# Two adapter layers on eight cores: the transfers of the adapter ids move to ScalarE's queue, the gather of the up rows moves behind the second product, and the start's rounding order and zero matmuls change

## The diff under test

The two small transfers of ids go from SyncE's queue to the front of ScalarE's. The gather of the up rows waits for `product_done` 2, that is for the end of early(1). ScalarE rounds the second x part ahead of the A0 columns, and the down columns of layer 0 ahead of the third x part; VectorE's rests follow, with the row numbers of the up gather behind the first down rest, and the diagonal of chunk 1 ahead of the second down rest. The zero matmuls go from 27 + (0, 3, 2, 6) to 26 + (0, 3, 4, 2).

```diff
-WARM_UP = 27
-
-FILL = [0, 3, 2, 6]
+WARM_UP = 26
+
+FILL = [0, 3, 4, 2]
@@ block.sync
-            sp.dma_start(ids[:].rearrange("p a b -> p (a b)"), ids_in).then_inc(ids_landed, 16)
             sp.dma_start(first_raw[:], w_t[early_chunk(0)]).then_inc(first_landed, 16)
             load_x(0, 0)
             load_x(0, 1)
-            sp.dma_start(ids_up1[:].rearrange("p a b -> p (a b)"), ids_in[HALF:P]).then_inc(ids_up1_landed, 16)
-
             sp.wait_ge(gather_issued, 1)
@@ block.scalar
+            act.dma_start(ids[:].rearrange("p a b -> p (a b)"), ids_in).then_inc(ids_landed, 16)
+            act.dma_start(ids_up1[:].rearrange("p a b -> p (a b)"), ids_in[HALF:P]).then_inc(ids_up1_landed, 16)
             act.wait_ge(warm_set, 1)
             nc.scalar.copy(warm[:, 1:2], warm[:, 0:1])
             round_first()
             round_a11(0)
+            round_a11(1)
             round_A0(0)
-            for u in range(1, UNITS):
-                round_a11(u)
             round_down(0)
+            round_a11(2)
+            round_a11(3)
             round_down(1)
@@ block.vector
             rest_first()
             rest_a11(0)
             rest_A0(0)
+            rest_a11(1)
+            rest_down(0)
             dve.wait_ge(ids_up1_landed, 16)
             (rows_up1: two operations)
-            for u in range(1, UNITS):
-                rest_a11(u)
-            rest_down(0)
+            rest_a11(2)
+            rest_a11(3)
+            add_diagonal(1)
             rest_down(1)
-            add_diagonal(1)
             rest_w1_half()
@@ block.gpsimd
             pool.wait_ge(rows_up1_ready, 1)
+            pool.wait_ge(product_done, 2)
             pool.indirect_dma_start(up_raw[HALF:P], None, up_in,
                                     bass.IndirectOffsetOnAxis(ap=rows_up1[:, 1:2], axis=0)
                                     ).then_inc(up1_landed, 16)
```

## The program it belongs to

```python
def layer0(x, A, B, ids):                 # rank 16, scaling 1
    Bx = einsum('bni,bri->bnr', x, B[ids])
    return einsum('bnr,bor->bno', Bx, A[ids])
def layer1(x, weight, bias, a, b, scales, ids):
    base = einsum('bsi,oi->bso', x, weight) + bias
    low = einsum('bsi,bri->bsr', x, a[ids])
    return base + scales[ids][:, None, None] * einsum('bsr,bor->bso', low, b[ids])
x = x + layer0(x, A, B, ids0)             # x: 8 x 512 x 2048 f32, 64 adapters
x = x + layer1(x, W, bias, a, b, scales, ids1)   # W: 2048 x 2048 f32, 8 adapters
```

## Baseline

| what | value |
|---|---|
| time, median of 3 runs | 200.85 us (200.41 to 201.63) |
| the profiled execution: its time, its span | 199.56 us, 197.8 us |
| spans of the 8 cores | 196.5 to 197.8 us |
| TensorE busy, VectorE, ScalarE | 192.5, 138.6, 104.1 us |
| TensorE's waits over the span | 1.5 us (zeros), 0.9 us (xa rest), 0.2 us (w_ops rest) |
| TensorE's granted clock | 1.0 from 0 to 50 us |
| moved at 5-10, 10-15, 15-20, 20-25, 25-30 us | 269, 300, 223, 289, 320 GB/s |
| SyncE issues ids, first weights, first two x transfers | 0.75, 1.20, 1.66 us |
| rest of w1's first half starts (VectorE) | 17.59 us |
| rest of chunk 4 starts, takes | 26.82 us, 1.23 us |

### Its profile

How to read it: one execution, slowest core, us unless ns; L and a number is a source line. 1 busy time by engine, 2 the same in 40 slices (tenths; PEclk the granted TensorE clock), 3 DMA queues, 4 the chain that set the end, 5 groups by cost and what they waited for, 6 DMA issues and landing times.

```text
span 197.8 us, 3735 instructions; the slowest of 8 cores (196.5 to 197.8 us)
## 1 busy us (share of the span) xinstructions
PE 192.5 (97%) x1497; PEld 188.2 (95%) x1497; DVE 138.6 (70%) x174; ACT 104.1 (53%) x175; POOL 24.8 (13%) x39
## 2 busy tenths in 40 slices
PE   7989999999999999999999999999999999999994
PEld 5769999999999999999999999999999999999994
DVE  1346487868999779979789774875865776764411
ACT  2346585479654976865273652562562562563210
POOL 4120000311150301002030010010020020020000
PEclk9999999999999999999999999999999999999999
DMA  3999999999989783755289089099079089253102
GB/s 62 272 301 227 282 324 304 316 317 276 313 294 204 170 246 148 219 150 89 56 253 243 0 225 277 7 228 263 16 209 283 17 199 257 92 96 80 53 3 80
DMA packets 18545, 36.83 MB, mean 186 GB/s; under 512 B 1984, under 2 KB 12224, under 8 KB 18464
## 3 DMA queue, kind: packets, MB, share of 16 engines
q1 hardware_dynamic: 16128, 30.43, 50.7%
q0 software_dynamic: 2400, 6.16, 17.1%
HBM read 32.39 MB, written 4.19 MB: 185 GB/s over the span
## 4 chain that ended last, share of the span: by engine, by line
PE 86%; DMA 9%; SPq 1%; DVE 1%; ACT 1%; POOL 1%; issue 0%; ACTq 0%
PE bank L1075 27%; PE bank L1077 26%; PE bank L1079 26%; DMA w_raw<-w_t 8%; PE bank L1090 2%; PE bank L1147 1%; PE bank L1149 1%; DMA ids<-ids_in 1%; SPq L355 1%; DVE w_ops L772 1%; POOL adp L1037 1%; PE bank L1137 1%; ACT w_ops L491 1%; SPq L350 0%; PE bank L1155 0%
## 5 line engine op out<-in xcount | busy, mean ns | idle before, releaser
L1075 PE MATMUL bank<-xa,w_ops 128*128 128x272 f32 (+1 forms) x152 | 44.3, 291 | 0.2 <-DVE w_ops L772 0.2
L1079 PE MATMUL bank<-xa,w_ops 128*128 128x272 f32 (+1 forms) x152 | 43.7, 287 | 0.0
L1077 PE MATMUL bank<-xa,w_ops 128*128 128x272 f32 (+1 forms) x152 | 43.6, 287 | 0.0
L1075 PE MATMUL bank<-xs,w_ops 128*128 128x272 f32 (+1 forms) x112 | 32.2, 287 | 0.0
L1079 PE MATMUL bank<-xs,w_ops 128*128 128x272 f32 (+1 forms) x112 | 32.0, 286 | 0.0
L1077 PE MATMUL bank<-xs,w_ops 128*128 128x272 f32 (+1 forms) x112 | 32.0, 286 | 0.0
L1075 PEld LDWEIGHTS bank<-xa,w_ops 128*128 128x128 f32 x152 | 28.6, 188 | 0.7 <-DVE w_ops L772 0.4
L1077 PEld LDWEIGHTS bank<-xa,w_ops 128*128 128x128 f32 x152 | 28.8, 190 | 0.0
L1079 PEld LDWEIGHTS bank<-xa,w_ops 128*128 128x128 f32 x152 | 28.6, 188 | 0.0
L772 DVE TENSOR_TENSOR w_ops<-w_raw,w_ops 128x1024 fp32r<-128x1024 f32 (+1 forms) x18 | 21.0, 1172 | 6.7 <-ACT w_ops L491 4.3
L1077 PEld LDWEIGHTS bank<-xs,w_ops 128*128 128x128 f32 x112 | 21.3, 190 | 0.0
(11 more groups left out here) (141 smaller groups left out, 443.6 us busy)
## 6 DMA issues: line engine op xcount, KB each, us to landing
w_raw<-w_t SPq DMA_DIRECT2D x24, 512.0 KB, 8.3
quads<-w_t SPq DMA_DIRECT2D x12, 512.0 KB, 8.3
x_raw<-x_t SPq DMA_DIRECT2D x16, 256.0 KB, 8.9
out_t<-stage SPq DMA_DIRECT2D x32, 128.0 KB, 5.9
quads<-w_t POOLq DMA_DIRECT2D x4, 512.0 KB, 8.6
t_odd<-w_t POOLq DMA_DIRECT2D x4, 512.0 KB, 7.9
raw_s<-w_t SPq DMA_DIRECT2D x3, 512.0 KB, 9.8
x_raw<-x_t SPq DMA_DIRECT2D x1, 1024.0 KB, 12.8
```

The lines of the kernel that those rows point to most:

```text
L1075: nc.tensor.matmul(bank_[:, at_], op[:, 0, k], x_op[:, k, 0, at_], start=fresh and k == 0, stop=False, skip_group_check=not fresh)
L1077: nc.tensor.matmul(bank_[:, at_], op[:, 0, k], x_op[:, k, 1, at_], start=False, stop=False, skip_group_check=not fresh)
L1079: return nc.tensor.matmul(bank_[:, at_], op[:, 1, k], x_op[:, k, 0, at_], start=False, stop=stop and k == KQ - 1, skip_group_check=not fresh)
```

## Measured

Slower: a run takes 1.3% more time than it did.

The changed kernel takes 203.31 us (median, 202.24 to 205.77) against 200.69 us before (199.61 to 201.63) on the same chip: ratio 1.0134, 95% interval 1.0091 to 1.0176. It is slower by 1.3%, 2.6 us by the medians, where 1.6 us less had been forecast.

The account below looks back on a forecast made before the run. Start bound by the last x quarter with six zero matmuls behind it, and by the third weight chunk. Fourth product 25.5 to 23.8 us gains 1.7, 1.6 kept: 200.85 - 1.6 = 199.2 us, 8 in 10 between 198.0 and 200.6.

Parts of the forecast that it names:

- the move of ids: Start of the kernel: ids leave SyncE's queue, so the first weights are sent 0.45 us earlier.
- the strongest way to a slower kernel: Start: ids land 2 us later, delaying the first product; moved gather delays chunk 4 by 2 us; 202.9 us; slower-by-over-1% chance 0.05.
- The gain of 1.7 us from the rest: TensorE's start: fourth product begins at 23.8 us instead of 25.5 us; 1.6 us of the gain kept.
- what is gained or lost at the start reaches the end: TensorE after 25.5 us: it has no wait, so a gain there reaches the end, and nothing else does.

## Looking back

### Why the prediction was wrong

**The main cause.** The ids transfers were moved from the head of SyncE's queue, where nothing ran ahead of them, to ScalarE's, where they go at the same moment as the first 512 KB of weights and x. They then landed 3.5 to 5.6 us after issue instead of 1.6 to 2.2 us. The adapter gathers hang on ids, and so does the gate that holds SyncE's later x and weight transfers until the first gather is issued; with these two the first product and the down product behind it are late. On four of the eight cores ids took 5.4 to 5.6 us, and there the down product starts at 19.3 to 20.2 us instead of 16.0 to 17.0. With the two transfers put back and the rest of the change kept, the kernel took 200.17 us (0.9990 of the kernel before, 0.9952 to 1.0029); with them moved and nothing else changed, 204.35 us (1.0173, 1.0112 to 1.0234). The move of ids is the whole loss, from both sides.

**The step that failed: the move of ids was entered as a gain of 0.45 us and a cost of nothing.** The gain was real (the first weights went at 0.75 instead of 1.20 us). The cost, 1.8 to 4.0 us on ids by core, was named only as the strongest way to a slower kernel, ids racing the first weights and landing "some 2 us later", for 202.9 us, and a slowdown of over 1% was given a chance of 0.05. The first half of that way is what came. Its other half, another 2 us on weight chunk 4 from the moved gather, did not: from the down product to the end the cores take as long as before. That 202.9 us lies near the measured time is in part luck. The profile before gave a warning that was passed by: its own small transfer issued behind bulk, the second ids transfer of 2.2 KB on SyncE's queue, took 6.7 us to land on the profiled core, while the first, of 4.5 KB with nothing ahead, took 1.7 us. The number of bytes did not set the time of these small transfers; what was in flight did.

The Trainium skill, on the page "DMA: Bandwidth & Descriptors", section "Issuing engines are not separate DMA queues", says that transfers started by different engines run on the same 16 DMA engines and that spreading them saves only issue time. The trace agrees: 0.45 us of issue time was saved, and the small transfer was not sped up. On all eight cores ids landed only 0.1 to 0.2 us after the first weights. From 2 to 4 us, while both were in flight on core 0, the queues of SyncE (q1) and of ScalarE (q10) moved this (packets, MB, share of the DMA engines):

```profile
q1 hardware_dynamic: 117, 0.42, 71.6%
q10 hardware_dynamic: 81, 0.00, 2.6%
```

The two queues moved packet counts of a like size and very unlike bytes. The ids transfer of 4.5 KB is 128 rows of 36 bytes, and the packets of SyncE's queue were about 4 KB each at first (41 for 0.17 MB from 2 to 3 us), which by estimate makes 128 for the 512 KB of first weights: as many as ids has rows. The Trainium skill, the same page, section "Queues, rings and completion order", says that each DMA engine takes turns between the queues and changes only after a whole packet. The trace agrees as far as it goes: by turns a transfer of 4.5 KB in 128 rows has no lead over one of 512 KB in 128 packets, and the two ended together. No run changed the number of rows of ids, so this reason is a reading that fits, not one that is shown.

**That ScalarE's queue is slow in itself fell.** With the first weights held until ids had landed, ids on ScalarE's queue took 1.6 to 1.8 us on every core. The kernel still took 202.93 us: the weights and x then went 1.7 us later, and on four cores TensorE's first product waited 2.5 to 4.1 us behind the second x part.

**That the lower clock makes the loss fell.** Three of the four late cores ran part of the stretch from 10 to 20 us at the lower clock (mean 0.64 from 10 to 15 us on core 7) after a 3.0 us wait. With 12 more zero matmuls the clock stayed up and the kernel took 203.68 us: on core 0 the second adapter gather landed at 17.90 us all the same (17.98 with 26), and its span was 200.4 us (200.5).

**The gain of 1.7 us from the rest was too large a term.** The prediction had the later gather of the up rows, the new rounding order and the fewer zero matmuls start the fourth product 1.7 us earlier. That was read from one core, the slowest of the profiled execution, which started the down product at 17.1 us and then waited 0.2 us for the third weight chunk. The other cores started it at 15.1 to 17.0 us, and on only three of the eight did the waits for weights reach 0.2 to 1.2 us. Chunk 3 did come 1.6 us earlier with ids back on SyncE's queue and the rest kept (the identity is added to its diagonal tile at a mean of 19.9 instead of 21.5 us, where the prediction had about 2), but the down product moved only from a mean of 16.3 to 15.8 us: it follows the first product, at 10.3 us against 10.2, by 24 matmuls and nine zero matmuls of 0.21 us or more. The time with ids back, 200.17 us, is not told apart from that of the kernel before. With the later gather also undone it took 201.38 us (1.0029, 1.0000 to 1.0058). So the later gather may be worth some 0.8 us, and the new rounding order with the new zero counts may cost some 0.6 us; neither is clear of the noise, and the order was not told apart from the counts.

**That what is gained or lost at the start reaches the end held.** From the start of the down product to the end the cores take 180.2 to 182.3 us, whether late or early, and 180.1 to 181.9 us before the change.

### What to carry to other kernels

Ask of every small transfer that heads a chain what else is in flight when it goes: alone it took 1.7 us, beside 512 KB of the other queue up to 5.6 us, and a second queue gave it no way past. Put it first with bulk behind it on the same queue: 0.45 us ahead of the first weights was enough for 1.6 to 2.2 us on every core. Holding the bulk back until it has landed also made it early (1.6 to 1.8 us), but the kernel still took 202.93 us. Hold the later bulk that competes with the gather that follows: without that hold the changed kernel took 207.02 us instead of 203.31. Read a start-up stage on all cores before sizing a gain: the time is the slowest core's, and a gain seen on one core need not be the one that counts.

### What was not expected of the hardware

The late cores were not spread at random. In the profiled execution after, one core of each of the pairs (0,1), (2,3), (4,5), (6,7) had its first weights and ids early (first weights 3.3 to 3.5 us after issue) and the other late (5.2 to 5.5 us). Which of the two was early was not fixed: with 38 zero matmuls the late ones were 0, 2, 4 and 6; without the gate that holds SyncE's later transfers 1, 3, 5 and 6. With ids ahead of the weights on SyncE's queue and the rest of the change kept, no such split was seen, neither in ids (1.6 to 1.9 us) nor in the first weights (4.9 to 5.7 us). With the first weights held until ids had landed it came back, with ids early on all cores: the first weights took 3.6 to 4.1 us on cores 1, 2, 5 and 6 and 4.4 to 4.9 us on the others, and it was the first four that then waited for x. The Trainium skill, "HBM Reference", section "Specifications (TRN2)", says that the two cores of a pair share the bandwidth of their memory, and the pairing of early and late cores fits that; that the two cores of a pair take turns there was not tested.
